# Two of three column parts computed in turn, matmul by matmul, on two PSUM banks

## The chip, the cores and the metric

The kernel runs on one core of a Trainium2 chip. The metric is the time of one execution on the device in microseconds (us). Of several runs the median is given.

## The reference, cut to what matters

`x` is 64 batches of 64 channels by 1024 numbers. For each batch a small network over `cond_128` gives weights `att` over 8 mixing matrices. They mix the batch's channels, then a linear layer with an additional low-rank term (LoRA, one of three adapters or none per batch) follows, and its result is added to `x`:

```python
agg_w = jnp.einsum('bk,koi->boi', att, weight[..., 0])      # 64 x 64 per batch
agg_b = att @ bias_k
h = jnp.einsum('boi,bih->boh', agg_w, x) + agg_b[:, :, None]
y = jnp.einsum('bsd,od->bso', h, ffn_weight) + ffn_bias     # 1024 x 1024
y = y + (h @ A[adapter].T) @ B[adapter].T                   # rank 16
out = x + y
```

## The kernel before, in words

A tile is two batches, 128 rows of `x`; there are 32 tiles. The kernel changes the order of the products: it first multiplies the transposed `x` of a tile with the linear layer's weights and the three adapters' `A` beside each other (`wa`, 1072 columns, kept in SBUF), which gives `z`; then it mixes the rows of `z` with the tile's block-diagonal mixing matrix `blk`.

Precision is held by splitting: a number is stored as a high part of a shorter format (fp32r) and a low part that holds the rest. A product of two such numbers is three matmuls (high x high, high x low, low x high). So `z` takes, for each 128-row chunk `c` of 8 chunks, the three matmuls of line 855.

The 1072 columns are three parts: columns 0 to 358, 358 to 716, and 716 to 1072 (356 columns, of which the last 48 are the adapters' `A`). `ORDER = (2, 0, 1)` is the order in which they are computed, so "part k=0" is the last third of the columns. Each part has its own PSUM bank (`z_ps[h]`) and is 24 matmuls in `main_part(j, s, k)`.

When a part is done (`z_done[k]`), ScalarE copies it into `z_hi` (line 472, `z_high`), and then VectorE takes the difference into `z_lo` (line 619, `z_low`). For k=0 VectorE ahead of that takes the adapters' 48 columns (`p_own`, a sum, `p_sel`: lines 609 to 614), from which `mix_p` makes the adapters' mixed rows with one matmul (line 873), and `t_chain` turns those into `t_parts` (lines 635 to 638, with ScalarE's line 482 between).

`finish(j)` does the second half of a tile. For each of two halves of 512 columns it adds three matmuls of `blk` with `z` (line 879) and one of `t_parts` with `b_sel` (line 900) into `out_ps`. `add_x` on VectorE (line 707) adds `x`, and SP's queue stores the tile. `b_sel`, the tile's choice among the adapters' `B`, is built by ScalarE (line 487) and by two VectorE operations of 1024 columns (line 652, `b_rest`).

Every engine has its own order, written out by hand, over the tiles; they meet by semaphores only. In steady state, for tile j:

- TensorE: part k=0 of j, `finish(j-1)`, part k=1 of j, `mix_p(j)`, part k=2 of j.
- ScalarE: `z_hi` of k=2 of j-1, `xt_hi` of j+1, `z_hi` of k=0, `blk_hi`, start of `b_sel`, `z_hi` of k=1, `t_high`.
- VectorE: `z_lo` of k=2 of j-1, `xt_lo` of j+1, `z_lo` of k=0 with `p_sel`, `slot_now`, `blk_lo`, `add_x(j-1)`, `b_rest(j)`, `z_lo` of k=1, `t_chain(j)`.
- SP's queue: the load of `x_t` of j+2 behind `xt_lo`, the store of j-1 and the load of `x` behind `add_x`.

A part's bank may be written again only when the last tile's `z_lo` of that part has read it; `main_part` waits for it (`z_lo_ready[k]`), and part k=0 also for `xt_lo`. Tiles 0 and 1 have an order of their own, woven into the loading of the weights. After tile 31 `finish_last(31)` does the last second half, beginning with `t_parts`.

Of the kernel before, what the change touches and what calls it, by code (L numbers as in the profile page):

```python
# [26 lines left out]
KC = HID // P  # L27
# [4 lines left out]
PARTS = [(0, THIRD), (THIRD, 2 * THIRD), (2 * THIRD, COLS)]  # L32

ORDER = (2, 0, 1)
# [10 lines left out]
XT0 = 2  # L45
# [31 lines left out]
def adaln_ffn(nc, x, x_t, cond_pack, b2, mixw, bias_k, wa, ffn_bias, lora_b, starts, consts, out):  # L77
# [10 lines left out]
    with ctx:  # L88
        def sb(name, shape, dt=F32):
            return ctx.enter_context(nc.sbuf_tensor(name, shape, dt))  # L90

        def ps(name, shape):
            return ctx.enter_context(nc.psum_tensor(name, shape, F32))

        def sem(name):
            return ctx.enter_context(nc.semaphore(name))


        wa_hi = sb("wa_hi", [P, KC, COLS], F32R)
        wa_lo = sb("wa_lo", [P, KC, COLS], F32R)  # L100
# [8 lines left out]
        xt_hi = sb("xt_hi", [P, 2, KC, P], F32R)  # L109
        xt_lo = sb("xt_lo", [P, 2, KC, P], F32R)  # L110
# [66 lines left out]
        z_ps = [ps(f"z_ps{h}", [P, HALF]) for h in range(NPART)]  # L177
# [78 lines left out]
        xt_lo_ready = sem("xt_lo_ready")  # L256
        blk_hi_ready = sem("blk_hi_ready")
        blk_lo_ready = sem("blk_lo_ready")
        z_done = [sem(f"z_done{k}") for k in range(NPART)]
        z_hi_ready = [sem(f"z_hi_ready{k}") for k in range(NPART)]  # L260
        z_lo_ready = [sem(f"z_lo_ready{k}") for k in range(NPART)]
# [22 lines left out]
        def in_first(j, count):  # L284
            return isinstance(j, int) and j < count
# [532 lines left out]
        def _(pe):  # L818
# [18 lines left out]
            def main_part(j, s, k, chunks=range(KC)):  # L837

                h = ORDER[k]
                lo, hi = PARTS[h]  # L840
                if not in_first(j, 1):

                    pe.wait_ge(z_lo_ready[k], j)
                    if k == 0:
                        pe.wait_ge(xt_lo_ready, j + XT0)
                for c in chunks:
                    if in_first(j, 1) and k == 0 and c % (KC // XT0) == 0:

                        pe.wait_ge(xt_lo_ready, c // (KC // XT0) + 1)
                    if in_first(j, 1) and c % PIECE_KC == 0:  # L850
                        n = PIECES.index((h, c))
                        pe.wait_ge(wa_hi_ready, n + 1)
                        pe.wait_ge(wa_lo_ready, n + 1)
                    for i, (x_part, w_part) in enumerate(((xt_hi, wa_hi), (xt_hi, wa_lo), (xt_lo, wa_hi))):
                        mm = pe.matmul(z_ps[h][:, 0:hi - lo], x_part[:, s, c, :], w_part[:, c, lo:hi],  # L855
                                       start=(c == 0 and i == 0), stop=(c == KC - 1 and i == 2))
                if chunks[-1] == KC - 1:
                    mm.then_inc(z_done[k], 1)

            def mix_p(j):  # L860

                pe.wait_ge(p_ready, j + 1)
                if in_first(j, 1):
                    pe.wait_ge(p_sel_cleared, 1)

                    pe.wait_ge(agg_b_low_ready, 1)
                    pe.wait_ge(agg_b_hi_ready, 1)
                    pe.wait_ge(blk_even, OG // 2)
                    pe.wait_ge(blk_odd, OG // 2)
                else:  # L870

                    pe.wait_ge(t_summed, j)
                pe.matmul(t_ps[:, 0:P], p_sel[:], mix_blk[:, j, :], start=True, stop=True).then_inc(t_mixed, 1)  # L873

            def finish(j, s):

                def mix_z(h):
                    for i, (blk, z) in enumerate(((blk_hi, z_hi), (blk_hi, z_lo), (blk_lo, z_hi))):
                        pe.matmul(out_ps[h][:], blk[:, s, :], z[:, s, HALVES[h]], start=i == 0, stop=False)  # L879

                pe.wait_ge(blk_lo_ready, j + 1)
                for k in range(NPART):
                    pe.wait_ge(z_lo_ready[k], j + 1)
                if in_first(j, 1):

                    pe.wait_ge(misc_whole, 1)
                    for h in range(NH):
                        mix_z(h)
                for h in range(NH):
                    if not in_first(j, 1):  # L890

                        pe.wait_ge(half_added, NH * (j - 1) + h + 1)
                        mix_z(h)
                    if h == 0:
                        if in_first(j, 1):
                            pe.wait_ge(misc_split, 1)
                        pe.wait_ge(b_sel_ready, j + 1)
                        pe.wait_ge(t_hi_ready, j + 1)
                        pe.wait_ge(t_lo_ready, j + 1)
                    mm = pe.matmul(out_ps[h][:], t_parts[:], b_sel[:, s, HALVES[h]], start=False, stop=True)  # L900
                    mm.then_inc(half_done, 1)
# [24 lines left out]
            def attention():  # L926

                pe.wait_ge(ident_made, 1)
                pe.wait_ge(att_ready, 1)
                pe.matmul(cond_ps[:, 192:192 + BATCH], att_rep[:].rearrange("b g k -> b (g k)"), ident[:],  # L930
                          start=True, stop=True).then_inc(att_t_summed, 1)

            def mixing():

                pe.wait_ge(mixw_in, 16 * NPAIR)
                pe.wait_ge(diag_ready, NPAIR)
                for q in range(OG):
                    cols = slice(q % 2 * OSET * TILES, (q % 2 + 1) * OSET * TILES)
                    mm = pe.matmul(setup_ps[q // 2][:, cols], mixw_sb[:, q, :, :].rearrange("p b i -> p (b i)"),
                                   att_diag[:].rearrange("p o t -> p (o t)"), start=True, stop=True)  # L940
                    if q % 2 == 1:
                        mm.then_inc(mixw_summed, 1)
                    if q == 1:

                        pe.wait_ge(bias_k_in, 16)
                        pe.wait_ge(att_t_ready, 1)
                        pe.matmul(cond_ps[0:BATCH, 0:CHAN], att_t[:], bias_k_sb[:],
                                  start=True, stop=True).then_inc(agg_b_summed, 1)

            def weight_sums():  # L950

                pe.wait_ge(ones_made, 1)
                pe.wait_ge(a_spread_ready, NLORA + 1)
                for a in range(NLORA):
                    mm = pe.matmul(spare_ps[1][:, a:a + 1], a_spread[:, a, :], ones[:, 0:1], start=True, stop=True)
                mm.then_inc(sums_done, 1)
                pe.wait_ge(wa_sum_ready, NPART)
                for h, bank in enumerate((spare_ps[0], out_ps[1])):
                    pe.matmul(bank[:], ones[:], wa_sum[:, HALVES[h]], start=True, stop=True).then_inc(sums_done, 1)

            def step(j, s):
                if in_first(j, 1):
                    main_part(0, 0, 0, range(ATT_CHUNK))
                    attention()
                    main_part(0, 0, 0, range(ATT_CHUNK, KC))
                    mixing()
                    main_part(0, 0, 1)

                    main_part(1, 1, 0)
                    main_part(0, 0, 2)  # L970
                    mix_p(0)
                    return
                if in_first(j, 2):
                    weight_sums()
                    main_part(1, 1, 1)
                    main_part(1, 1, 2)
                    finish(0, 0)
                    mix_p(1)
                    return
                main_part(j, s, 0)  # L980
                finish(j - 1, 1 - s)
                main_part(j, s, 1)
                mix_p(j)
                main_part(j, s, 2)

            all_steps(pe, step)
            finish_last(TILES - 1, (TILES - 1) % 2)

# [51 lines left out]
```

## Time and profile before

| | |
|---|---|
| median of 3 runs | 502.47 us (502.34 to 503.11) |
| span of the profiled execution, first to last instruction | 499.2 us |
| the same execution beside it | no time of its own is shown; the median lies 3.3 us above its span |
| TensorE matmul, busy | 464.9 us, 93% |
| VectorE, busy | 291.9 us, 58% |
| ScalarE, busy | 150.3 us, 30% |
| mean granted TensorE clock | 0.969 |

A profile's span runs from the first to the last instruction. Its matmul durations are longer than the distance from one matmul to the next, since matmuls are pipelined; the distance between their starts is what a matmul costs in a stream. The granted clock is 1.00 at TensorE's full level of 2.4 GHz and 0.50 at 1.2 GHz.

### The profile page before, as it was taken

To read this page: it belongs to the slowest core of one execution; us is meant where nothing else is said; L and a number is where in the kernel's file an instruction comes from. 1 tells how busy PE (TensorE), PEld (TensorE's weight loads), DVE (VectorE), ACT (ScalarE), POOL (GpSimd) and SP (SyncE) were. 2 spreads that over 40 slices of the span, in tenths; PEclk is the share of its full clock that TensorE was granted. 3 is DMA by queue.
4 is the path that set the end of the run, shared out by engine and by line. 5 is a ranking of instruction groups with operands and counts; after the bars stand their busy time and mean duration, and the time that the engine had idled before them with its cause. 6 is when DMAs were issued, how large, how long until landed. Compare 5 with 4: busy or idle time off the path is not lost.

```text
span 499.2 us, 7487 instructions
## 1 busy us (share of the span) xinstructions
PE 464.9 (93%) x2711; PEld 448.5 (90%) x2711; DVE 291.9 (58%) x531; ACT 150.3 (30%) x257; POOL 33.9 (7%) x28
## 2 busy tenths in 40 slices
PE   6878309999999999999999999999999999999997
PEld 5676309999999999999999999999999999999996
DVE  7999328555565566555556556655555655665544
ACT  6842202332223233233222323323322232332321
POOL 4993000000000000000000000000000000000000
PEclk8889857999999999999999999999999999999999
DMA  8869304233333332223333333222333333322112
GB/s 241 269 141 110 127 26 171 89 122 126 126 126 126 126 126 85 83 91 119 126 126 126 126 126 125 84 87 91 118 126 126 126 126 126 123 83 92 57 66 84
DMA packets 19759, 58.66 MB, mean 118 GB/s; under 512 B 3686, under 2 KB 6886, under 8 KB 19528
## 3 DMA queue, kind: packets, MB, share of 16 engines
q1 hardware_dynamic: 19752, 58.57, 35.6%
q8 instruction: 4, 0.07, 0.1%
q14 instruction: 3, 0.02, 0.0%
HBM read 41.71 MB, written 16.86 MB: 117 GB/s over the span
## 4 chain that ended last, share of the span: by engine, by line
PE 85%; DMA 8%; DVE 4%; SPq 1%; issue 1%; ACT 0%; DVEq 0%
PE z_ps L855 72%; PE out_ps L879 8%; DMA agg_b_all<-agg_b_scratch 7%; PE out_ps L900 3%; DVE wa_lo L593 2%; PE t_ps L873 1%; DMA wa_stage<-in_wa 1%; SPq L354 1%; DMA agg_b_scratch<-cond_all 0%; DVE xt_lo L581 0%; DVE under L668 0%; DVE starts_f L663 0%; DVE b_sel L740 0%; PE out_ps L921 0%; DVE p_sel L614 0%
## 5 line engine op out<-in xcount | busy, mean ns | idle before, releaser
L855 PE MATMUL z_ps<-wa_hi,xt_hi 128*128 128x358 f32 (+1 forms) x768 | 257.1, 335 | 9.5 <-DVE wa_lo L593 7.1
L855 PE MATMUL z_ps<-wa_lo,xt_hi 128*128 128x358 f32 (+1 forms) x768 | 252.8, 329 | 0.0
L855 PE MATMUL z_ps<-wa_hi,xt_lo 128*128 128x358 f32 (+1 forms) x768 | 252.4, 329 | 0.0
L855 PEld LDWEIGHTS z_ps<-wa_hi,xt_hi 128*128 128x128 f32 x768 | 146.4, 191 | 13.5 <-issue 9.4
L855 PEld LDWEIGHTS z_ps<-wa_lo,xt_hi 128*128 128x128 f32 x768 | 146.4, 191 | 1.4 <-issue 0.2
L855 PEld LDWEIGHTS z_ps<-wa_hi,xt_lo 128*128 128x128 f32 x768 | 146.8, 191 | 0.0
L472 ACT ACTIVATE z_hi<-z_ps 128x358 fp32r<-128x358 f32 (+1 forms) x96 | 43.6, 454 | 236.3 <-PE z_ps L855 236.2
L619 DVE TENSOR_TENSOR z_lo<-z_ps,z_hi 128x358 fp32r<-128x358 f32 (+1 forms) x96 | 49.0, 511 | 98.6 <-ACT z_hi L472 98.6
L652 DVE SCALAR_TENSOR_TENSOR b_sel<-b_all,slot_now,b_sel 96x1024 fp32r<-96x1024 f32 x64 | 81.7, 1277 | 1.1
L487 ACT ACTIVATE b_sel<-b_all,slot_now 96x1024 fp32r<-96x1024 f32 x32 | 36.8, 1152 | 43.0 <-DVE slot_now L643 43.0
L581 DVE TENSOR_TENSOR xt_lo<-xt_stage,xt_hi 128x1024 fp32r<-128x1024 f32 x30 | 37.9, 1262 | 11.7 <-ACT xt_hi L454 11.7
L900 PE MATMUL out_ps<-b_sel,t_parts 128*128 128x512 f32 x62 | 24.6, 399 | 19.5 <-DVE b_sel L740 19.5
L707 DVE TENSOR_TENSOR out_tile<-out_ps,x_tile 128x512 f32<-128x512 f32 x64 | 41.0, 682 | 0.8 <-PE out_ps L921 0.8
L609 DVE TENSOR_TENSOR p_own<-z_ps,row_masks 128x48 f32<-128x48 f32 x32 | 6.7, 208 | 56.3 <-ACT z_hi L472 56.3
L454 ACT ACTIVATE xt_hi<-xt_stage 128x1024 fp32r<-128x1024 f32 x31 | 32.6, 1051 | 0.0
L900 PEld LDWEIGHTS out_ps<-b_sel,t_parts 128*128 128x128 f32 x62 | 11.8, 192 | 22.4 <-DVE b_sel L740 19.9
L879 PE MATMUL out_ps<-z_hi,blk_lo 128*128 128x512 f32 x62 | 24.4, 393 | 0.0
L879 PE MATMUL out_ps<-z_lo,blk_hi 128*128 128x512 f32 x62 | 24.4, 393 | 0.0
L879 PE MATMUL out_ps<-z_hi,blk_hi 128*128 128x512 f32 x62 | 24.3, 391 | 0.0
L482 ACT ACTIVATE t_parts<-t_sum 128x128 fp32r<-128x128 f32 x32 | 10.0, 311 | 47.4 <-DVE t_sum L635 47.4
L635 DVE SCALAR_TENSOR_TENSOR t_sum<-agg_b_all,slot_now,t_ps 128x128 f32<-128x128 f32 x32 | 10.8, 338 | 17.6 <-DMA agg_b_all<-agg_b_scratch 17.6
L593 DVE TENSOR_TENSOR wa_lo<-wa_stage,wa_hi 128x716 fp32r<-128x716 f32 (+1 forms) x12 | 17.2, 1448 | 1.4 <-ACT wa_hi L464 1.3
(109 smaller groups left out, 224.5 us busy)
## 6 DMA issues: line engine op xcount, KB each, us to landing
x_tile<-in_x SPq DMA_DIRECT2D x32, 512.0 KB, 4.1
xt_stage<-in_x_t SPq DMA_DIRECT2D x31, 512.0 KB, 4.7
out<-out_tile SPq DMA_DIRECT2D x31, 512.0 KB, 3.0
wa_stage<-in_wa SPq DMA_DIRECT2D x8, 358.0 KB, 5.1
agg_b_all<-agg_b_scratch SPq DMA_DIRECT2D x6, 256.0 KB
wa_stage<-in_wa SPq DMA_DIRECT2D x4, 356.0 KB, 6.1
x_tile<-in_lora_b SPq DMA_DIRECT2D x1, 768.0 KB, 7.6
xt_stage<-in_x_t SPq DMA_DIRECT2D x2, 256.0 KB, 4.1
```

The lines of the kernel that those rows point to most:

```text
L454: act.activation(xt_hi[:, s, :, :], xt_stage[:, s, :, :], ACT.Copy).then_inc(xt_hi_ready, 1)
L472: act.activation(z_hi[:, s, cols], z_ps[h][:, 0:cols.stop - cols.start], ACT.Copy).then_inc(z_hi_ready[k], 1)
L487: act.activation(b_sel[0:MISC, s, :], b_all[0:MISC, 0, :].bitcast(F32), ACT.Copy, scale=slot_now[0:MISC, s, 0:1]).then_inc(b_begun, 1)
L581: dve.tensor_tensor(xt_lo[:, s, :, :], xt_stage[:, s, :, :], xt_hi[:, s, :, :].bitcast(F32), ALU.subtract).then_inc(xt_lo_ready, 1)
L593: dve.tensor_tensor(wa_lo[:, c:c + PIECE_KC, lo:hi], wa_stage[:, n % PIECE_SLOTS, :, 0:hi - lo], wa_hi[:, c:c + PIECE_KC, lo:hi].bitcast(F ...
L619: dve.tensor_tensor(z_lo[:, s, cols], z_ps[h][:, 0:width], z_hi[:, s, cols].bitcast(F32), ALU.subtract).then_inc(z_lo_ready[k], 1)
L635: dve.scalar_tensor_tensor(out=t_sum[:], in0=agg_b_all[:, bass.ts(j, P)], scalar=slot_now[:, s, NLORA:NLORA + 1], in1=t_ps[:, 0:P], op0=AL ...
L652: dve.scalar_tensor_tensor(out=b_sel[0:MISC, s, :], in0=b_all[0:MISC, a, :].bitcast(F32), scalar=slot_now[0:MISC, s, a:a + 1], in1=b_sel[0 ...
L707: dve.tensor_tensor(out_tile[:, s, HALVES[h]], out_ps[h][:], x_tile[:, s, HALVES[h]], ALU.add).then_inc(half_added, 1)
L855: mm = pe.matmul(z_ps[h][:, 0:hi - lo], x_part[:, s, c, :], w_part[:, c, lo:hi], start=(c == 0 and i == 0), stop=(c == KC - 1 and i == 2))
L879: pe.matmul(out_ps[h][:], blk[:, s, :], z[:, s, HALVES[h]], start=i == 0, stop=False)
L900: mm = pe.matmul(out_ps[h][:], t_parts[:], b_sel[:, s, HALVES[h]], start=False, stop=True)
```

## The change

In the steady tiles (2 to 31), parts k=0 and k=1 are no longer computed one behind the other. `main_two` goes through chunks and products once and issues each matmul twice, for k=0 and for k=1, into their two banks. It first waits for both banks' `z_lo` of the last tile. Both `z_done` come with its last two matmuls. `finish(j-1)` follows behind both parts, then part k=2, then `mix_p(j)`, which stood ahead of part k=2. Tiles 0 and 1, `finish_last` and all other engines are as before.

```diff
+            def main_two(j, s):
+
+                pe.wait_ge(z_lo_ready[0], j)
+                pe.wait_ge(z_lo_ready[1], j)
+                pe.wait_ge(xt_lo_ready, j + XT0)
+                for c in range(KC):
+                    for i, (x_part, w_part) in enumerate(((xt_hi, wa_hi), (xt_hi, wa_lo), (xt_lo, wa_hi))):
+                        for k in range(2):
+                            lo, hi = PARTS[ORDER[k]]
+                            mm = pe.matmul(z_ps[ORDER[k]][:, 0:hi - lo], x_part[:, s, c, :], w_part[:, c, lo:hi],
+                                           start=(c == 0 and i == 0), stop=(c == KC - 1 and i == 2))
+                            if c == KC - 1 and i == 2:
+                                mm.then_inc(z_done[k], 1)
+
...
-                main_part(j, s, 0)
+                main_two(j, s)
                 finish(j - 1, 1 - s)
-                main_part(j, s, 1)
+                main_part(j, s, 2)
                 mix_p(j)
-                main_part(j, s, 2)
```

## Rows read from the trace of the kernel before

**Rows 1.** The page: busy us of each engine, and the chain's shares by line.
```profile
PE 464.9 (93%) x2711; PEld 448.5 (90%) x2711; DVE 291.9 (58%) x531; ACT 150.3 (30%) x257; POOL 33.9 (7%) x28
...
PE z_ps L855 72%; PE out_ps L879 8%; DMA agg_b_all<-agg_b_scratch 7%; PE out_ps L900 3%; DVE wa_lo L593 2%; PE t_ps L873 1%; DMA wa_stage<-in_wa 1%; SPq L354 1%; DMA agg_b_scratch<-cond_all 0%; DVE xt_lo L581 0%; DVE under L668 0%; DVE starts_f L663 0%; DVE b_sel L740 0%; PE out_ps L921 0%; DVE p_sel L614 0%
```

**Rows 2.** Windows; busy us by engine (PE, PEld, DVE, ACT, POOL), granted clock, DMA.
```profile
253.86:267.72 13.86, 13.86 (x83) 13.53 (x83) 7.83 (x15) 3.98 (x8) 0.00 (x0) 1.00 0.33 112
...
74.00:79.60 5.60, 5.57 (x18) 5.38 (x19) 5.07 (x9) 2.66 (x4) 0.00 (x0) 0.50 0.02 7
```

**Rows 3.** Timeline of TensorE in one steady tile: start us, duration us, what.
```profile
253.86 0.33 PE L855 MATMUL z_ps<-wa_lo,xt_hi 128*128 128x358 f32 x1
...
257.49 0.33 PE L855 MATMUL z_ps<-wa_hi,xt_lo 128*128 128x358 f32 x1
...
257.65 0.33 PE L855 MATMUL z_ps<-wa_hi,xt_hi 128*128 128x356 f32 x1
...
261.39 0.32 PE L855 MATMUL z_ps<-wa_hi,xt_lo 128*128 128x356 f32 x1
...
261.55 0.39 PE L879 MATMUL out_ps<-z_hi,blk_hi 128*128 128x512 f32 x1
...
262.24 0.39 PE L900 MATMUL out_ps<-b_sel,t_parts 128*128 128x512 f32 x1
...
262.47 0.40 PE L879 MATMUL out_ps<-z_hi,blk_hi 128*128 128x512 f32 x1
...
263.16 0.39 PE L900 MATMUL out_ps<-b_sel,t_parts 128*128 128x512 f32 x1
...
263.39 0.33 PE L855 MATMUL z_ps<-wa_hi,xt_hi 128*128 128x358 f32 x1
```

**Rows 4.** Timeline of ScalarE and VectorE in the same tile and the one ahead.
```profile
249.77 1.15 ACT L487 ACTIVATE b_sel<-b_all,slot_now 96x1024 fp32r<-96x1024 f32 x1 [1.25 <-DVE slot_now L643]
249.84 1.28 DVE L707 TENSOR_TENSOR out_tile<-out_ps,x_tile 128x512 f32<-128x512 f32 x2
...
251.04 2.58 DVE L652 SCALAR_TENSOR_TENSOR b_sel<-b_all,slot_now,b_sel 96x1024 fp32r<-96x1024 f32 x2
...
254.17 0.53 DVE L619 TENSOR_TENSOR z_lo<-z_ps,z_hi 128x358 fp32r<-128x358 f32 x1 [0.55 <-ACT z_hi L472]
...
261.75 0.43 ACT L472 ACTIVATE z_hi<-z_ps 128x308 fp32r<-128x308 f32 x1 [2.48 <-PE z_ps L855]
```

**Rows 5.** Timeline, tiles 0 and 1: TensorE going again behind VectorE.
```profile
38.91 0.89 DVE L593 TENSOR_TENSOR wa_lo<-wa_stage,wa_hi 128x716 fp32r<-128x716 f32 x1
...
39.94 0.40 PE L855 MATMUL z_ps<-wa_hi,xt_hi 128*128 128x358 f32 x1 [0.49 <-DVE wa_lo L593]
...
40.18 0.33 PE L855 MATMUL z_ps<-wa_lo,xt_hi 128*128 128x358 f32 x1
...
48.41 0.52 DVE L619 TENSOR_TENSOR z_lo<-z_ps,z_hi 128x358 fp32r<-128x358 f32 x1
...
48.98 0.43 PE L855 MATMUL z_ps<-wa_hi,xt_hi 128*128 128x358 f32 x1 [0.77 <-DVE z_lo L619]
...
49.25 0.33 PE L855 MATMUL z_ps<-wa_lo,xt_hi 128*128 128x358 f32 x1
```

**Rows 6.** Timeline, the last tile: `mix_p`, `t_chain`, and the start of `finish_last`.
```profile
489.09 0.39 PE L873 MATMUL t_ps<-mix_blk,p_sel 128*128 128x128 f32 x2
...
490.24 0.34 DVE L635 SCALAR_TENSOR_TENSOR t_sum<-agg_b_all,slot_now,t_ps 128x128 f32<-128x128 f32 x1
...
490.96 0.28 DVE L638 TENSOR_TENSOR t_parts<-t_sum,t_parts 32x128 fp32r<-32x128 f32 x1 [0.38 <-ACT t_parts L482]
...
493.27 0.63 PE L911 MATMUL out_ps<-b_sel,t_parts 128*128 128x512 f32 x2
```

**Rows 7.** Timeline of TensorE after the long stop, twelve slots apart.
```profile
75.77 0.50 PE L855 MATMUL z_ps<-wa_lo,xt_hi 128*128 128x356 f32 x1
...
79.33 0.50 PE L855 MATMUL z_ps<-wa_lo,xt_hi 128*128 128x356 f32 x1
```

## The prediction

> **What bounds the kernel now.** I read the busy times first, then the chain that ended last, then the mean over one tile, and last the rows of one tile on TensorE, ScalarE and VectorE.
>
> TensorE is busy 93% of the span, and the matmuls of line 855 alone make up 72% of the chain that ended last [rows 1]. In the steady stretch one tile takes 13.86 us, in which TensorE is busy for all 13.86 us at the full granted clock of 2.4 GHz, while VectorE works 7.83 us and ScalarE 3.98 us [rows 2]. So a tile costs what its 72 + 8 + 1 matmuls cost, and nothing else is on the path. No edit that leaves those matmuls alone can make a tile shorter; an edit can make it longer if it puts a wait of TensorE's onto the path.
>
> The waits that matter are those for PSUM banks. Each part's bank may be written again only when `z_lo` of the last tile (line 619) has read it. In the trace `z_lo` of the second part ends at 254.17 + 0.53 = 254.70 [rows 4], and its bank is next written at 263.39 [rows 3]. That is 8.69 us of slack.
>
> **What the change does, part by part.**
>
> *Number and shape of the matmuls.* Nothing is removed and nothing added: 48 matmuls of two parts now alternate, the same 24 of the third follow, the same 8 of `finish` and the one of `mix_p` stand between or behind. The stationary operand now repeats more often, but repeats bring no saving: of the three products the first two already share `xt_hi`, and each has its own weight load and keeps its own slot of about 0.16 us [rows 3].
>
> *Spacing when the bank changes with every matmul.* No row shows a run of alternating banks, so I bound it by the single changes of bank. Within a part the spacing is (261.39 - 257.65)/23 = 0.1626 us at 356 columns and (257.49 - 253.86)/22 = 0.165 us at 358 [rows 3]. Across a change it is 0.16 (257.49 to 257.65), 0.16 (261.39 to 261.55), 0.23 (262.24 to 262.47) and 0.23 (263.16 to 263.39), where the 512-column matmuls in one bank also come every 0.23 on average over 262.47 to 263.16 [rows 3]. The sum over four changes is 0.78 us against 0.7876 us expected without any price, 2 ns each. With rows rounded to 10 ns I bound a change at 5 ns either way. I take nothing, since that is what the rows are nearest to.
>
> *A new wait in front of each tile.* `main_two(j)` waits for `z_lo` of both parts of tile j-1, where the first part used to wait for its own alone. VectorE's queue is unchanged, and in it the second `z_lo` stands far back: behind the first part's `p_own`, sum, `p_sel` and `z_lo`, the two additions of `add_x`, and the two long `b_sel` operations of `b_rest`. Before, that place cost nothing, because the second part ended 9 us later anyway. Now both parts end together and the bank is wanted 13.86 us after the tile began. I add up the chain from the first matmul of `main_two`:
>
> 1. The last matmul of the first part is the 47th: 46 slots of (0.1626 + 0.165)/2 = 0.1638 make 7.53 us.
> 2. From its start to ScalarE's `z_hi`: 261.75 - 261.39 = 0.36 us [rows 3, 4].
> 3. From `z_hi` to VectorE's `add_x`: 249.84 - (261.75 - 13.86), the `z_hi` of the tile ahead, = 1.95 us [rows 2, 4]. All that it needs is as near as before: `finish` follows `main_two` as it followed the first part, so its halves are ready some 0.9 and 0.6 us before their additions.
> 4. From `add_x` to the first `b_sel`: 251.04 - 249.84 = 1.20 us; the two `b_sel`: 2.58 us [rows 4].
> 5. The second `z_lo`, no longer waiting for a matmul: 0.53 us, started 0.08 us before the end of the one ahead of it, as the `b_sel` starts 0.08 before the end of the additions (249.84 + 1.28 - 251.04) [rows 4]. 0.45 us. ScalarE's second `z_hi` is hidden: it follows `b_sel` on ScalarE (249.77 + 1.15, so ready to begin 3 us after the first `z_hi`) and takes about as long as the first, 0.43 us, while VectorE is on its own `b_sel` until 5.73 us. If that cover were gone it would cost up to these 0.43 us.
> 6. From the end of a `z_lo` to TensorE going again. Twice the trace shows it. `z_lo` ends at 48.41 + 0.52 = 48.93 and the second matmul behind it starts at 49.25, so the first one's slot began at 49.25 - 0.16 = 49.09, 0.16 us after. `wa_lo` ends at 38.91 + 0.89 = 39.80, and by the same count TensorE goes at 40.02, 0.22 us after [rows 5]. I take 0.22, because here too another wait (for `xt_lo`) stands behind the one that is late.
>
> Together 7.53 + 0.36 + 1.95 + 1.20 + 2.58 + 0.45 + 0.22 = 14.29 us from tile to tile, where TensorE's own work is 13.86. TensorE stands still 0.43 us in each tile. Tiles 2 to 31 run `main_two`, so this comes 29 times between them: 12.5 us. For tile 2 itself nothing changes, since its `z_lo` are over before its matmuls.
>
> The rule of the Trainium skill that bears on this place (Perfetto Trace Analysis, Matmuls) says that independent groups should rotate through different banks so that one group's evacuation overlaps the next group's matmuls. The change does use two banks, but ends their groups together, so one evacuation less has matmuls of its own to hide behind. By a plain reading that more banks in turn are better, this place would cost nothing and the tile stay at 13.86 us; by the rows it costs 0.43.
>
> *`mix_p` moves behind the third part.* In the steady tiles it costs nothing: its `p_sel` is ready long before, and `t_chain`, which waits for it, starts on VectorE only after the second `z_lo` (14.07 us), when `mix_p` is about over: the matmuls ahead of it take 48 x 0.1638 + 8 x 0.23 + 24 x 0.165 = 13.66 us, its own two passes 0.39 [rows 6], 14.05 in all. VectorE then has 5 us until the next first part ends. In the last tile there is no such cover, as `finish_last` opens with `t_parts`. Its `t_sum` can start at about 14.1; `t_sum`, ScalarE's copy and the subtraction take 490.96 + 0.28 - 490.24 = 1.00 us [rows 6]; with 0.22 us for the restart TensorE goes at 15.3 us. Before, `finish_last` followed 13.86 us after the tile's start without a wait (493.27 [rows 6]). That is 1.5 us once. The third part's `z_lo` is then at 15.7 us and wanted at 16.6.
>
> *Transfers.* No DMA is added or moved in SP's queue. The loads and stores hang on `xt_lo` and `add_x`, which come in the same order, once per tile, and each tile is a little longer. I cost them at nothing.
>
> **Sum.** 12.5 + 1.5 = 14.0 us. The profiled execution has a span of 499.2 us, 3.3 us below the 502.47 us median of the runs, and I let those 3.3 us stand: 499.2 + 14.0 = 513.2 us of span, 516.5 us as a run.
>
> **The rivals.**
>
> *A. Alternating banks close a gap between matmuls, and the kernel gets faster.* At the half clock of 1.2 GHz [rows 2] 12 slots of 356 columns take 79.33 - 75.77 = 3.56 us, 0.2967 each [rows 7]; half of that is 0.1483, but at the full clock a slot is 0.1626 [rows 3]. So some 14 ns in each slot don't shrink with the clock. If they came from adding into the same bank again and fell away, the chain would be 46 x 0.0143 = 0.66 us shorter: 13.63 us, still above TensorE's own 13.86 - 0.69 = 13.17. Then 29 x (-0.23) + 1.5 = -5.2 us: 497.3 us. From about 10.5 ns per matmul on, the gain outweighs the wait. Against it speak the four changes of bank above, which come at the old spacing. The Trainium skill (TensorE: Matmul & The Clock Gate, Wait — 56ns, not 53.3ns?) gives a stream's spacing at full clock as the columns over 2.4 GHz and some 2.5 ns, an estimate of 151 ns here against the 164 of the rows; if alternating brought the slots to that, the time by the same working would be about 499 us.
>
> *B. The wait is not on the path.* If VectorE came to the second `z_lo` 0.43 us earlier than my chain, TensorE would not stand and only the tail would be left: 504.0 us, or within 0.2% of the time before if the tail is shorter too. For it speaks that six pieces are added up; against it that all but the last are read from one and the same steady tile.
>
> *C. The stalls cost the clock.* After the one long stop before 74 us the matmuls ran at 1.2 GHz for 5.6 us [rows 2, 7]. Were each tile to lose that, 19 slots of 0.134 us extra make 2.5 us per tile, 74 us in all: 590 us. Against it: after stops of 0.77 and 0.49 us early on, the slots were 0.16 us at once [rows 5].
>
> **How the numbers follow.** The forecast's own bounds: restart 0.16 and 5 ns less per change of bank give 14.29 - 0.06 - 0.23 = 14.00, so 29 x 0.14 + 1.4 = 5.5 us, 508 us; 5 ns more give 14.53, so 29 x 0.67 + 1.5 = 20.9 us, 523 us. I give the forecast 0.88, rival A 0.06, rival B 0.04, rival C 0.02. The range 508 to 523 holds the forecast's bounds and leaves out the rivals. 0.2% of 502.47, 1 us, is about what a measurement of this kernel can tell. Faster 0.06 (A), same 0.04 (B, with a shorter tail), slower 0.90.
>
> **What would show it.** In the changed kernel the tile should take 14.2 to 14.4 us, with some 29 idle stretches of TensorE ahead of line 855's matmuls put down to `z_lo` on VectorE, each 0.3 to 0.5 us. On VectorE `z_lo` of the second part should follow the `b_sel` without idle time. The slots should stay at 0.16 us and the granted clock at 1.00 after 84 us. The last tile should show a stop of about a microsecond ahead of `finish_last`. I would be wrong if the slots were shorter than 0.155, or if TensorE showed no idle time between tiles.

## The result and the profile after

The changed kernel takes 519.55 us (median of 4 runs, 518.79 to 520.09) against 502.79 us of the kernel before in the same comparison: a ratio of 1.0343 [1.0317, 1.0369]; the medians differ by 16.8 us. Run a second time, it took 519.24 us against 502.07 us, 1.0353 [1.0328, 1.0378]. A ratio here compares the fast runs of the two kernels and is not the quotient of the two medians, which would be 1.0333 and 1.0342. The forecast was 516.5 us, 14.0 us slower. The profiled execution has a span of 518.0 us.

The page of the changed kernel: busy us by engine, and the chain that ended last, by engine.

```profile
PE 474.8 (92%) x2711; PEld 452.8 (87%) x2711; DVE 293.9 (57%) x531; ACT 144.8 (28%) x257; POOL 31.8 (6%) x28
...
PE 51%; DVE 25%; issue 10%; DMA 8%; ACT 3%; DVEq 1%; SPq 1%
```

TensorE is still called 92% busy, against 93% in [rows 1], and would pass for the bound. The chain says otherwise: TensorE's share of it is 51%, and VectorE, which had no part in a steady tile, now has 25%. The busy time even grew by 10 us with the same 2711 matmuls. Most of that is a part of each stop that is shown as busy: below, a stop of 0.53 us per tile has only 0.29 us of idle time, and 27 such tiles make 6.5 us. A busy share hides such a stall; the distance between starts does not.

Windows, changed kernel: busy us by engine, granted clock, DMA, for one steady tile and for the whole steady stretch.

```profile
252.44:266.83 14.39, 14.10 (x83) 13.58 (x83) 7.83 (x16) 3.86 (x7) 0.00 (x0) 1.00 0.31 109
...
84.00:498.00 414.00, 405.96 (x2361) 391.08 (x2361) 225.36 (x434) 109.10 (x202) 0.00 (x0) 1.00 0.31 111
```

A tile takes 14.39 us where it took 13.86 [rows 2]. VectorE's work in it is the same 7.83 us, and the granted clock is 1.00 all along.

The chain of the changed kernel through that tile, in order of time: start us, us, what ("issue" is time in which the profile shows nothing waited for).

```profile
251.68 0.53 DVE z_lo L619
252.21 0.23 issue
252.44 7.94 PE z_ps L869 x47
260.40 0.44 ACT z_hi L472
...
261.04 0.22 DVE p_own L609
...
262.44 1.20 DVE out_tile L707 x2
263.64 1.20 DVE b_sel L652
264.90 1.17 issue
266.07 0.53 DVE z_lo L619
266.60 0.23 issue
266.83 7.95 PE z_ps L869 x47
```

This is the loop that the prediction added up. 47 of the 48 alternating matmuls are on it (up to the end of the first part), then ScalarE's `z_hi`, VectorE's queue down to the second `z_lo`, and TensorE again. `finish`, the third part and `mix_p` are no longer on it. The "issue" of 1.17 us is the second `b_sel` operation; VectorE was at work.

The timeline of the same tile has the pieces. Start us, duration us, what; "x2" are the two matmuls of a pair.

```profile
252.44 0.59 PE L869 MATMUL z_ps<-wa_hi,xt_hi 128*128 128x356 f32 x2 [0.29 <-DVE z_lo L619]
252.87 0.49 PE L869 MATMUL z_ps<-wa_lo,xt_hi 128*128 128x356 f32 x2
...
260.05 0.49 PE L869 MATMUL z_ps<-wa_hi,xt_lo 128*128 128x356 f32 x2
260.37 0.40 PE L893 MATMUL out_ps<-z_hi,blk_hi 128*128 128x512 f32 x1
...
260.40 0.43 ACT L472 ACTIVATE z_hi<-z_ps 128x308 fp32r<-128x308 f32 x1 [5.95 <-PE z_ps L869]
...
262.36 1.28 DVE L707 TENSOR_TENSOR out_tile<-out_ps,x_tile 128x512 f32<-128x512 f32 x2
...
263.56 2.59 DVE L652 SCALAR_TENSOR_TENSOR b_sel<-b_all,slot_now,b_sel 96x1024 fp32r<-96x1024 f32 x2
...
266.07 0.52 DVE L619 TENSOR_TENSOR z_lo<-z_ps,z_hi 128x358 fp32r<-128x358 f32 x1
```

22 pairs from 252.87 to 260.05 take 7.18 us, 0.3264 a pair and 0.163 a matmul: alternating banks neither slows nor speeds the stream. The first pair is delayed. `z_lo` ends at 251.68 + 0.53 = 252.21, and the first pair's slot, counted back from the second pair, began at 252.87 - 0.33 = 252.54: TensorE went again 0.33 us after `z_lo`, not 0.22. The rest agrees: 23 pairs to 260.05 are 7.51 us (forecast 7.53 for 46 matmuls), `z_hi` 0.35 us later (0.36), the additions 1.96 after it (1.95), `b_sel` 1.20 after those (1.20), and from there to the end of `z_lo` 3.03 (2.58 + 0.45).

The last tile of the changed kernel:

```profile
510.25 0.52 DVE L619 TENSOR_TENSOR z_lo<-z_ps,z_hi 128x358 fp32r<-128x358 f32 x1
510.45 0.38 PE L887 MATMUL t_ps<-mix_blk,p_sel 128*128 128x128 f32 x2
510.87 0.35 DVE L635 SCALAR_TENSOR_TENSOR t_sum<-agg_b_all,slot_now,t_ps 128x128 f32<-128x128 f32 x1
...
511.59 0.28 DVE L638 TENSOR_TENSOR t_parts<-t_sum,t_parts 32x128 fp32r<-32x128 f32 x1 [0.38 <-ACT t_parts L482]
...
512.02 0.70 PE L925 MATMUL out_ps<-b_sel,t_parts 128*128 128x512 f32 x2 [1.19 <-DVE t_parts L638]
```

`finish_last` stands still for 1.19 us until `t_parts` is there, where it had no wait in [rows 6].

Where the time went: from tile 2 to tile 31 the starts of ScalarE's `b_sel` operation (line 487) lie 506.47 - 89.49 = 416.98 us apart, and 485.28 - 83.45 = 401.83 us in the kernel before, 15.2 us less. That is slightly under 29 times (14.39 - 13.86), since the last two of the 29 distances are only 14.13 and 14.12 us; a part of the reason is seen below. The last tile's stop is some 1.2 to 1.4 us more, 16.5 us together. The medians differ by 16.8 and 17.2. The spans of the two profiled executions differ by 18.8; the further 2 us lie ahead of these tiles, in the set-up, of which more below.

### The profile page after: what moved, and what is told of

The parts are those of the page before. It is cut to its first block, busy times and chain, and to the rows that moved or that the text cites. A ratio compares the mean times of both kernels' runs of the same rounds, so it can differ in the third digit from the quotient of the medians.

```text
span 518.0 us, 7515 instructions
## 1 busy us (share of the span) xinstructions
PE 474.8 (92%) x2711; PEld 452.8 (87%) x2711; DVE 293.9 (57%) x531; ACT 144.8 (28%) x257; POOL 31.8 (6%) x28
## 4 chain that ended last, share of the span: by engine, by line
PE 51%; DVE 25%; issue 10%; DMA 8%; ACT 3%; DVEq 1%; SPq 1%
PE z_ps L869 46%; DVE b_sel L652 6%; DMA agg_b_all<-agg_b_scratch 6%; DVE out_tile L707 6%; DVE z_lo L619 3%; PE z_ps L855 3%; ACT z_hi L472 2%; DVE wa_lo L593 2%; DVE blk_lo L624 1%; DVE p_own L609 1%; DVE p_sum L612 1%; DMA wa_stage<-in_wa 1%; PE out_ps L893 1%; SPq L354 1%; PE out_ps L914 0%
## 5 line engine op out<-in xcount | busy, mean ns | idle before, releaser
L869 PE MATMUL z_ps<-wa_hi,xt_hi 128*128 128x356 f32 x480 | 120.9, 333 | 8.0 <-DVE z_lo L619 7.8
L869 PE MATMUL z_ps<-wa_lo,xt_hi 128*128 128x356 f32 x480 | 118.3, 328 | 0.0
L869 PE MATMUL z_ps<-wa_hi,xt_lo 128*128 128x356 f32 x480 | 117.7, 327 | 0.0
L855 PE MATMUL z_ps<-wa_hi,xt_hi 128*128 128x358 f32 (+1 forms) x288 | 97.5, 338 | 8.3 <-DVE wa_lo L593 7.2
L855 PE MATMUL z_ps<-wa_hi,xt_lo 128*128 128x358 f32 (+1 forms) x288 | 96.1, 334 | 0.0
L855 PE MATMUL z_ps<-wa_lo,xt_hi 128*128 128x358 f32 (+1 forms) x288 | 95.8, 333 | 0.0
L869 PEld LDWEIGHTS z_ps<-wa_hi,xt_hi 128*128 128x128 f32 x480 | 83.5, 189 | 13.4 <-issue 13.4
L869 PEld LDWEIGHTS z_ps<-wa_hi,xt_lo 128*128 128x128 f32 x480 | 85.2, 190 | 0.0
L869 PEld LDWEIGHTS z_ps<-wa_lo,xt_hi 128*128 128x128 f32 x480 | 85.1, 189 | 0.0
L855 PEld LDWEIGHTS z_ps<-wa_hi,xt_hi 128*128 128x128 f32 x288 | 55.6, 193 | 11.9 <-issue 9.4
L855 PEld LDWEIGHTS z_ps<-wa_lo,xt_hi 128*128 128x128 f32 x288 | 55.7, 193 | 1.4 <-issue 0.2
L855 PEld LDWEIGHTS z_ps<-wa_hi,xt_lo 128*128 128x128 f32 x288 | 55.6, 193 | 0.0
L581 DVE TENSOR_TENSOR xt_lo<-xt_stage,xt_hi 128x1024 fp32r<-128x1024 f32 x30 | 36.7, 1224 | 11.7 <-ACT xt_hi L454 11.7
```

Of the source, the lines that this page charges most:

```text
L581: dve.tensor_tensor(xt_lo[:, s, :, :], xt_stage[:, s, :, :], xt_hi[:, s, :, :].bitcast(F32), ALU.subtract).then_inc(xt_lo_ready, 1)
L869: mm = pe.matmul(z_ps[ORDER[k]][:, 0:hi - lo], x_part[:, s, c, :], w_part[:, c, lo:hi], start=(c == 0 and i == 0), stop=(c == KC - 1 and i ...
```

## The experiments

The theory: the two parts now end together and both banks are wanted at once at the next tile's start, so the second `z_lo`, which stands behind `add_x` and `b_rest` on VectorE, comes too late, and TensorE stops in each tile. The rivals: alternating banks cost by itself; or the late `mix_p` does; or it is enough that two parts stand ahead of `finish`. "A tile" below is the distance between the starts of ScalarE's `b_sel` operation (line 487), averaged from tile 3 to tile 31: 13.86 us in the kernel before and 14.38 in the changed one (14.38 to 14.44 in the single tiles, 14.13 and 14.12 in the last two).

### The same order, but one part behind the other

```diff
-                main_two(j, s)
+                main_part(j, s, 0)
+                main_part(j, s, 1)
```

> The order of the changed kernel, but the two parts one behind the other instead of in turn: all of k=0, all of k=1, finish, k=2, mix_p. Theory (the second z_lo comes late because both parts end together and both banks are wanted at once at the tile's start): the second bank is now wanted only 3.9 us after the tile's start, so TensorE never stops, a tile takes 13.86 us, and only the late mix_p of the last tile is left, 1.4 us: 504.2 us. Rival (two parts in front of finish are what costs, in turn or not): near 519 us.

Measured: 502.94 us against 502.4, 1.0012 [0.9987, 1.0037]. A tile takes 13.82 us, and no steady tile has a wait of TensorE's for `z_lo`. With everything else as in the changed kernel, it is the alternation, matmul by matmul, that brings the loss: in sequence, the second bank is wanted one part later. In this order the second `z_lo` is also earlier: it ends 271.14 - 257.65 = 13.49 us after its tile's first matmul, against 266.59 - 252.54 = 14.05 in the changed kernel, since the first part is read while the second is still being computed. This run does not tell the two effects apart. Two parts ahead of `finish` cost nothing in the steady tiles; in the last, `finish_last` waits 1.19 us for `t_parts` here too.

### The second part read early

```diff
 # ScalarE
+                z_high(j, s, 1)
                 blk_high(j, s)
                 b_begin(j, s)
-                z_high(j, s, 1)
 # VectorE
                 z_low(j, s, 0)
+                z_low(j, s, 1)
                 take_slots(j, s)
                 blk_low(j, s)
                 add_x(j - 1, 1 - s)
                 b_rest(j, s)
-                z_low(j, s, 1)
```

> The changed kernel with the second part's z_hi and z_lo moved directly behind those of the first, ahead of the additions and of b_sel; the matmuls still alternate. Theory: the second bank is read some 4 us before it is wanted, TensorE does not stop, a tile takes 13.86 us, the last tile's 1.4 us stay: 504.2 us. Rival (alternating itself costs, by the spacing or at each start of a group of two banks): stays at 517 to 520 us. If alternating banks gained anything, it would show here as less than 503 us.

Measured: 504.5 us against 502.4, 1.0041 [1.0017, 1.0064]. The matmuls alternate as in the changed kernel, and windows of two tiles show TensorE without a gap:

```profile
255.70:269.54 13.84, 13.84 (x84) 13.51 (x83) 7.82 (x16) 3.75 (x8) 0.00 (x0) 1.00 0.32 114
269.54:283.38 13.84, 13.84 (x84) 13.51 (x83) 7.82 (x16) 3.86 (x7) 0.00 (x0) 1.00 0.31 114
```

The same VectorE work in another order takes the whole loss of the steady tiles away. So alternating costs nothing and gains nothing by itself, within some 0.02 us a tile: 13.84 us against 13.86. The 2 us that are left hold the last tile's stop (1.19 us in this profile too).

### A delay on VectorE, in the changed kernel and in the one before

```diff
                 b_rest(j, s)
+                dve.memset(wa_stage[:, 1, 1, :], 0.0)
                 z_low(j, s, 1)
```

> The changed kernel with a memset of 358 columns of an unused buffer on VectorE ahead of the second z_lo of each steady tile, some 0.3 us. Theory: that queue sets the tile, so each tile grows by all of it: 29 times what the memset takes, some 9 us, 528 us. Rival (TensorE's own restart or spacing sets the tile): no change, 519.5 us.

> The kernel before with the same memset at the same place. Theory: the second part's bank has 8.7 us to spare, no change, 502.8 us. Rival (VectorE is near the bound in the kernel before too): up to 9 us more.

In the changed kernel with the delay:

```profile
284.27 0.36 DVE L758 MEMSET wa_stage<- 128x358 f32 x1
...
284.55 0.46 DVE L619 TENSOR_TENSOR z_lo<-z_ps,z_hi 128x358 fp32r<-128x358 f32 x1
...
285.25 0.59 PE L870 MATMUL z_ps<-wa_hi,xt_hi 128*128 128x356 f32 x2 [0.62 <-DVE z_lo L619]
```

Measured: 529.02 us against 502.21, 1.0524 [1.0484, 1.0565]. A tile grows from 14.38 to 14.70 us, 0.32 for a memset of 0.36 us that overlaps its neighbours a little, and TensorE's stop from 0.29 to 0.62. In the kernel before the same memset leaves the tile at 13.86 us; the time is 502.87 us against 502.21, 1.0020 [1.0004, 1.0037]. These 0.7 us are not in the steady tiles. VectorE's queue ahead of the second `z_lo` is thus on the path of the changed kernel, nearly one for one, and was not in the one before.

### The late wait last

```diff
+                pe.wait_ge(xt_lo_ready, j + XT0)
                 pe.wait_ge(z_lo_ready[0], j)
                 pe.wait_ge(z_lo_ready[1], j)
-                pe.wait_ge(xt_lo_ready, j + XT0)
```

> The changed kernel with its three waits in another order: first xt_lo, whose value is worked out from the tile's number, then the two z_lo, the late one last. Theory (TensorE restarts in 0.34 us instead of the 0.22 forecast because behind the late wait its queue has to work out a value and take one more wait): the restart falls to 0.16 to 0.22 us, 0.12 to 0.18 less in 29 tiles, 3.5 to 5 us less than the changed kernel, 514.5 to 516 us. Rival (the restart is dear because the first two matmuls go to two banks): no change, 519.5 us.

Measured: 516.16 us against 502.21, 1.0285 [1.0257, 1.0314], where the changed kernel is at 1.0343 and 1.0353. A tile takes 14.28 us.

```profile
278.19 0.52 DVE L619 TENSOR_TENSOR z_lo<-z_ps,z_hi 128x358 fp32r<-128x358 f32 x1
...
278.85 0.57 PE L869 MATMUL z_ps<-wa_hi,xt_hi 128*128 128x356 f32 x2 [0.20 <-DVE z_lo L619]
279.25 0.49 PE L869 MATMUL z_ps<-wa_lo,xt_hi 128*128 128x356 f32 x2
```

`z_lo` ends at 278.71, and the first pair's slot began at 279.25 - 0.33 = 278.92, 0.21 us later. Only the order of three waits differs, and the restart falls by 0.12 us, to what the rows of before had shown for waits on constants [rows 5]. The first two matmuls still go to two banks, so they are not what makes it dear. In the changed kernel the wait that comes last by the code is for `xt_lo`, with a value worked out from the tile's number; that work stands behind the late wait in TensorE's queue.

Is it the one wait more behind the late one, or its value? The changed kernel's own trace tells. Tiles 2 to 29 run in a loop (`Fori`), where the tile's number is known only as the kernel runs; tiles 30 and 31 stand behind the loop with their numbers written in, so there the same three waits, in the same order, are for constants. Tile 30 of the changed kernel:

```profile
482.00 0.52 DVE L619 TENSOR_TENSOR z_lo<-z_ps,z_hi 128x358 fp32r<-128x358 f32 x1
...
482.63 0.56 PE L869 MATMUL z_ps<-wa_hi,xt_hi 128*128 128x356 f32 x2 [0.15 <-issue]
...
483.02 0.49 PE L869 MATMUL z_ps<-wa_lo,xt_hi 128*128 128x356 f32 x2
```

`z_lo` ends at 482.52, and the first pair's slot began at 483.02 - 0.33 = 482.69, 0.17 us later; tile 31 has 0.17 too, and in the kernel with the waits in the other order tile 30 has 0.22. So one more wait behind the late one costs nothing visible when it is for a constant; behind the late wait, the wait for a value that follows from the loop's number does. Whether the addition in that value or the wait on such a value takes the time is not separated.

### `mix_p`: late alone, and early again

```diff
 # in the kernel before
                 main_part(j, s, 1)
-                mix_p(j)
                 main_part(j, s, 2)
+                mix_p(j)
...
 # in the changed kernel
                 finish(j - 1, 1 - s)
+                mix_p(j)
                 main_part(j, s, 2)
-                mix_p(j)
```

> The kernel before with mix_p behind the third part and nothing else changed. Theory: hidden in the steady tiles, 1.4 us once in the last: 504.2 us. Rival (t_chain, held up on VectorE by the late mix_p, delays the next z_lo in every tile): 0.3 us or more in each of 30 tiles, 512 us or more.

Measured: 503.72 us against 502.4, 1.0025 [1.0001, 1.0049]; a tile takes 13.83 us, and `finish_last` waits 1.19 us for `t_parts`. As the theory had it.

> The changed kernel with mix_p back in front of the third part. Theory: the steady tiles are set by the second z_lo and stay at 14.39 us, the last tile's 1.4 us go: 518.1 us. Rival (mix_p behind the third part is part of what delays each tile): 0.22 us less in each tile, 512 to 513 us.

Measured: 517.9 us against 502.21, 1.0322 [1.0292, 1.0352]. The interval overlaps that of the changed kernel, so the time cannot show whether the last tile's 1.4 us went; it does rule out the rival's 512 to 513 us. The profile shows more, in part against the theory. A tile stays at 14.38 us, as expected, so `mix_p` has no part in the loss of each tile. But the last tile's stop did not go:

```profile
508.35 0.52 DVE L619 TENSOR_TENSOR z_lo<-z_ps,z_hi 128x358 fp32r<-128x358 f32 x1
508.79 0.34 DVE L635 SCALAR_TENSOR_TENSOR t_sum<-agg_b_all,slot_now,t_ps 128x128 f32<-128x128 f32 x1
...
509.93 0.70 PE L925 MATMUL out_ps<-b_sel,t_parts 128*128 128x512 f32 x2 [1.02 <-DVE t_parts L638]
```

`t_sum` follows the second `z_lo` directly. `mix_p` ended long before, but VectorE comes to `t_chain` no earlier. The last tile's stop has two causes that end at nearly the same time, the late `mix_p` and VectorE's queue; taking the first away leaves 1.02 of the 1.19 us.

### Towards a kernel without the loss

> As the one with the second part read early, and mix_p back in front of the third part. Theory: nothing is left of the loss, 502.8 us, the time before. Rival (alternating has a gain of its own that the wait hid): under 501.5 us.

This is the second part read early with `mix_p(j)` between `finish` and the third part. Measured: 503.85 us against 502.4, 1.0023 [1.0000, 1.0047]. A tile takes 13.82 us, but `finish_last` still waits 1.03 us for `t_parts`, for the reason just named: `t_chain` stands behind `b_rest`. So `t_chain` was moved too. At its new place it needs a wait of its own for `slot_now`, which it reads; without that wait nothing orders the read behind the write, and that version has no time:

```diff
                 add_x(j - 1, 1 - s)
+                dve.wait_ge(slot_now_ready, j + 1)
+                t_chain(j, s)
                 b_rest(j, s)
-                t_chain(j, s)
```

> The kernel with the second part read early and mix_p in front of the third part, and now also t_chain ahead of b_rest on VectorE (with its wait for slot_now). There the last tile still stopped TensorE for 1.03 us ahead of finish_last, as t_chain stood behind b_rest. Theory: that stop goes, tiles take 13.82 us, 29 x 0.03 us less than before: 501 to 502.5 us, not measurably apart from the kernel before and about 1 us under the kernel without this step. Rival (the stop is not t_chain's): the 1 us stays, 503.8 us.

Measured: 503.3 us against 502.89, 1.0007 [0.9986, 1.0029]. A tile takes 13.82 us, and the stop is still there:

```profile
490.11 2.60 DVE L652 SCALAR_TENSOR_TENSOR b_sel<-b_all,slot_now,b_sel 96x1024 fp32r<-96x1024 f32 x2
...
492.81 0.71 PE L926 MATMUL out_ps<-b_sel,t_parts 128*128 128x512 f32 x2 [1.10 <-issue]
```

`t_parts` is ready, but now `b_sel` ends at 492.71 and `finish_last` begins 0.1 us later: another operand of the same matmul is late. The expectation missed that. In the last tile all VectorE work that hangs on the first part starts one part later than before and has only the third part to hide behind. No version tried beats the kernel before.

### The set-up

> The changed kernel once more, for its set-up. Its first profile had tile 0 finish at 76.8 us, 2.7 us later than before, though nothing ahead of that was changed. Theory (chance of the set-up, as the loads and VectorE's work on the weights fall): another time within 73.8 to 76.8 us, and a median of 518 to 519.5 us. Rival (the changed program itself makes the set-up later): 76.5 us again.

> The kernel before, run as if it were another, to see what a comparison gives where nothing differs. Theory (differences of up to 0.3% between kernels with equal steady tiles are the set-up's): its tiles take 13.86 us, its first finish falls anywhere in 73.8 to 76.8 us, and the ratio may lie up to 0.2% off 1. Rival (the unexplained 0.1 to 0.3% of the kernels with 13.83 to 13.86 us tiles belong to their edits): within 0.1% of 1, first finish at 74.0 us again.

The set-up ends where tile 0's `finish` has its `b_sel`: the row is that matmul on TensorE's timeline. In this order: the kernel before, the same again, the changed kernel, the same again.

```profile
74.03 1.22 PE L900 MATMUL out_ps<-b_sel,t_parts 128*128 128x512 f32 x2 [19.46 <-DVE b_sel L740]
```

```profile
73.75 1.22 PE L900 MATMUL out_ps<-b_sel,t_parts 128*128 128x512 f32 x2 [19.81 <-DVE b_sel L740]
```

```profile
76.76 1.22 PE L914 MATMUL out_ps<-b_sel,t_parts 128*128 128x512 f32 x2 [19.62 <-DVE b_sel L740]
```

```profile
76.15 1.22 PE L914 MATMUL out_ps<-b_sel,t_parts 128*128 128x512 f32 x2 [19.31 <-DVE b_sel L740]
```

The kernel before against itself gives 501.63 us against 502.07, 1.0003 [0.9982, 1.0024], with tiles of 13.86 us. Its set-up came to the same place twice, and so, 2 to 3 us later, did that of the changed kernel, as the rival has it that the set-up goes with the program. But these are two profiles of each kernel, and the spans of single executions speak against it: the kernel before, run twelve times here, has spans of 497.9 to 501.7 us, of which the profiled one is the shortest, and the changed kernel's nine lie between 515.8 and 518.0. So differences of 2 us and more occur within one program. The two expectations left too much room to decide it. Of the other nine profiles two have it at 73.3 and 73.9 us (the two kernels of the section above) and seven between 75.6 and 76.2, among them the two that differ from the kernel before by one moved or one added operation of the steady tiles. Where these 2 us come from stays open. They are as much as the 0.1 to 0.4% that the kernels with tiles of 13.8 us differ from the one before, so no cause within the tiles should be read out of those differences.

## Why the prediction was right, and where it missed

- **What bounds the kernel, and the new wait.** Right, and shown by taking the wait away (reading early: 13.84 us a tile) and by adding to it (the memset: 0.32 us a tile, and none in the kernel before). The second `z_lo` had its slack from standing one part behind; the alternation took it.
- **Steps 1 to 5 of the chain.** Right within 0.02 us each.
- **Step 6, the restart of TensorE behind `z_lo`.** This term was mis-sized: "I take 0.22", measured 0.33. The reason given for 0.22, that "here too another wait" stands behind the late one, was a misreading: at both places of [rows 5] the code has nothing behind the late wait, and both are waits on constants. In `main_two` a wait whose value is worked out from the tile's number follows the late one. With the waits in another order 0.21 us was measured, and the tile came to 14.28 us, against the forecast's 14.29. As made, the change has 14.39 in the loop and less in the last two tiles; 15.2 us against the forecast's 12.5 are 2.7 of the 2.8 us by which the sum fell short. The forecast allowed nothing above 0.22 here. Its upper end came from 5 ns more at each change of bank (which make 14.52, not the 14.53 that it has), and that price turned out to be nothing: that the range had room for 519.55 us is luck, as far as this step goes.
- **Spacing.** Right: 0.163 us a matmul in alternation. Rival A did not come: the four single changes of bank in the rows had pointed the right way. The estimate of some 151 ns, worked out there from the Trainium skill (TensorE: Matmul & The Clock Gate, Wait — 56ns, not 53.3ns?), is not what this stream of weight loads and matmuls shows in either order.
- **`mix_p`.** Right in the steady tiles (13.83 us with `mix_p` late alone) and in size for the last (1.2 us of stop, 1.4 from tile to tile, forecast 1.5). The forecast put the 1.5 us down to `mix_p`, though its own sum has the second `z_lo` over at 14.07 us and `mix_p` at 14.05; with `mix_p` early again 1.02 us of the stop are left, so VectorE's queue alone makes most of it.
- **Rivals B and C.** Neither came: TensorE stood in each tile, and the granted clock stayed at 1.00 through stops of 0.3 to 0.6 us.
- **The rule of the Trainium skill** (Perfetto Trace Analysis, Matmuls), that independent groups should rotate through different banks so that the evacuation of one overlaps the next group's matmuls, agrees with the runs as to that aim. A second bank alone did not reach it here: two banks that fill together, with the second read late, lost 0.53 us a tile; in sequence, or with the second read early, nothing was lost.

## What to carry to other kernels

Interleaving two accumulations on two banks makes both end late and both be wanted early: the evacuation of the second loses the whole of a part's time to hide in, so add up the queue in front of its last reader before interleaving, or move that reader forward in the same edit. A bound of 93% busy says nothing about slack of a few tenths of a microsecond; the chain from a group's last matmul to the first of its next writer, added up from single rows, did. Where an engine has to wait at all, put the wait that comes last in time last in the code, behind all waits whose values have to be worked out from a loop's number: here that alone was worth 0.1 us a tile.

## What was not expected of the hardware

- The order of three waits in front of a matmul changed TensorE's restart from 0.33 to 0.21 us, 3 us over the kernel. With constants in place of values from the loop's number the order of the changed kernel had 0.17 us.
- TensorE's shown busy time grew from 464.9 to 474.8 us with the same matmuls at the same spacing: a stop can in part show as busy time.
- Where `mix_p` follows the third part, or `finish`, a tile takes 13.82 to 13.84 us instead of 13.86. This is below what the times here can tell, and no cause was looked for.
